# Macaron transformer block: four staging slots instead of two ahead of attention, and a row built in halves

**Trace summary.** The page is one execution under the profiler, slowest core; times in us unless marked ns, Lnnn a source line. Parts: engine busy times, 40 slices in busy tenths (PEclk is TensorE's granted clock), DMA queues, the critical chain, the costliest instruction groups (busy, mean ns, idle before and its releaser), DMA issues. The chain is left out here.

```text
span 2102.5 us, 17848 instructions; the slowest of 8 cores (2072.5 to 2102.5 us)
## 1 busy us (share of the span) xinstructions
PE 1555.8 (74%) x5640; PEld 417.7 (20%) x5640; DVE 566.0 (27%) x936; ACT 557.2 (27%) x615; POOL 96.2 (5%) x108
## 2 busy tenths in 40 slices
PE   3089999417758968698797977969797493599994
PEld 0022222102211212122121211212111130122221
DVE  3322211543230322314133141322401234411011
ACT  1221222010003343333333343333343002222220
POOL 0100000000100100000010000100000001000000
PEclk9588989658975878668585775867555697688886
DMA  7400000211021010200102001010000206000003
GB/s 236 126 0 0 1 0 1 61 40 38 23 64 27 11 40 1 51 1 11 41 1 51 0 19 32 10 32 1 21 0 0 80 13 188 1 1 0 1 0 160
DMA packets 63752, 72.69 MB, mean 35 GB/s; under 512 B 20487, under 2 KB 51351, under 8 KB 61614
## 3 DMA queue, kind: packets, MB, share of 16 engines
q1 hardware_dynamic: 63662, 71.54, 11.9%
HBM read 50.49 MB, written 12.58 MB: 30 GB/s over the span
## 5 line engine op out<-in xcount | busy, mean ns | idle before, releaser
L693 ACT ACTIVATE pt<-p_big 128x1024 bf16<-128x1024 f32 (+3 forms) x320 | 286.5, 895 | 588.6 <-PE p_big L654 332.9
L648 PE MATMUL p_big<-qgA,kgA 65*128 65x512 bf16 (+3 forms) x320 | 148.5, 464 | 124.9 <-ACT pt L693 66.3
L538 ACT ACTIVATE hb<-p_big 128x1024 bf16<-128x1024 f32 x128 | 130.9, 1024 | 331.6 <-PE p_big L461 329.7
L459 PE MATMUL p_big<-pb,v1b 128*128 128x512 bf16 x512 | 164.5, 405 | 14.8 <-DVE pb L496 14.8
L607 PE MATMUL p_big<-pt,v_pair 128*64 128x512 bf16 (+3 forms) x320 | 156.5, 489 | 0.0
L610 PE MATMUL p_big<-pt,v_pair 128*64 128x512 bf16 (+3 forms) x320 | 156.0, 488 | 0.0
L654 PE MATMUL p_big<-qgB,kgB 65*128 65x512 bf16 (+3 forms) x320 | 154.9, 484 | 0.0
L603 PE MATMUL p_big<-pt,ones_bf 128*1 128x512 bf16 (+3 forms) x320 | 153.6, 480 | 0.0
L599 PE MATMUL p_big<-pt,ones_bf 128*1 128x512 bf16 (+3 forms) x320 | 144.9, 453 | 0.3
L469 PE MATMUL p_big<-hb,u2b 128*128 128x512 bf16 x512 | 139.4, 397 | 4.7 <-ACT hb L538 4.7
L461 PE MATMUL p_big<-r_ones,r_b 1*128 1x512 bf16 x256 | 103.4, 404 | 0.0
(11 more groups left out here) (149 smaller groups left out, 1617.8 us busy)
## 6 DMA issues: line engine op xcount, KB each, us to landing
wstage<-u SPq DMA_DIRECT2D x40, 256.0 KB, 5.0
wstage<-v SPq DMA_DIRECT2D x40, 256.0 KB, 4.3
x<-xT SPq DMA_DIRECT2D x8, 1024.0 KB
outT<-x SPq DMA_DIRECT2D x8, 1024.0 KB, 10.2
wstage<-vw SPq DMA_DIRECT2D x16, 256.0 KB
vscr<-vb_s SPq DMA_DIRECT2D x32, 128.0 KB
v_pair<-vscr SPq DMA_DIRECT2D x8, 512.0 KB
wst<-ow SPq DMA_DIRECT2D x4, 1024.0 KB
```

Source lines behind the costliest of these rows:

```text
L459: tensor.matmul(psl, v1b[:, rc, 128 * fc:128 * (fc + 1)], pb[:, c % 2, rc, :], start=(rc == 0), stop=False)
L538: ACT.inc(scalar.activation(hb[:, 2 * (fp % 2):2 * (fp % 2) + 2, :], psl.rearrange("p (a b) -> p a b", a=2), AF.Gelu_apprx_tanh))
L648: mm = tensor.matmul(p_big[:, 0:w], kgA[:, ksl], qgA[:, lo:hi], start=True, stop=not first)
L693: ch["XA"].inc(scalar.activation(pt[:, :, i % 2, 0:w], p_big[:, 0:1024].rearrange("p (a b) -> p a b", a=2)[:, :, 0:w], AF.Exp))
```

**Timings so far.**

| | us |
|---|---|
| measured, median of 2 runs | 2110.3 (2088.66 to 2131.94) |
| the profiled execution's own time | 2104.04 |
| its span, slowest core (core 5) | 2102.5 |
| spans of the 8 cores | 2072.5 to 2102.5 |
| mean granted TensorE clock of the cores | 0.749 to 0.767 of full speed |
| TensorE busy with matmuls | 1555.8 (74%) |
| VectorE busy, ScalarE busy | 566.0 (27%), 557.2 (27%) |

**Computes.**

```python
x = x + 0.5 * ffn(layernorm(x), U1, V1, b1, U2, V2, b2)   # low rank 256, gelu, width 4096
x = x + attn(layernorm(x), Q_w, K_w, V_w, O_w, ...)       # 16 heads of 64, causal, softmax
x = x + 0.5 * ffn(layernorm(x), U1, V1, b1, U2, V2, b2)   # the same weights again
```

**Change tried.** The staging tile of the attention sublayer's loads becomes 2048 elements wide instead of 1024, so it has four slots: two for ScalarE, two for VectorE. The row of ones shrinks from 2048 to 1024 elements, and each of the two writes of `u_row` becomes two writes of 1024 elements. The FFN sublayers keep their own staging tile of 4096 elements (8 slots, shared by ScalarE, VectorE and GpSimd).

```diff
@@ -1018,9 +1018,10 @@
                 for h in range(2):
-                    ch["WS"].inc(vector.tensor_scalar(u_row[0:1, h, :], ones_sr[0:1, :],
-                                                      u_sc[0:1, 6 + h:7 + h], -1.0,
-                                                      OP.mult, OP.mult))
+                    for q2 in range(2):
+                        ch["WS"].inc(vector.tensor_scalar(
+                            u_row[0:1, h, 1024 * q2:1024 * (q2 + 1)], ones_sr[0:1, :],
+                            u_sc[0:1, 6 + h:7 + h], -1.0, OP.mult, OP.mult))
@@ -1058,7 +1059,7 @@
-                ct["ones_sr"] = mk(bctx, "ones_sr", [1, S], BF16)
+                ct["ones_sr"] = mk(bctx, "ones_sr", [1, 1024], BF16)
@@ -1089,7 +1090,7 @@
-                wstage0 = mk(vctx0, "wstage0", [128, 1024])
+                wstage0 = mk(vctx0, "wstage0", [128, 2048])
```

**Effect.** The kernel now needs 0.78% less time.

| | before | after |
|---|---|---|
| median | 2099.84 us (23 runs) | 2080.19 us (24 runs) |
| lowest, highest | 2082.28, 2137.59 | 2067.47, 2129.72 |
| span of the profiled execution, slowest core (core 5 in both) | 2102.5 | 2084.0 |
| mean span of its 8 cores | 2084.2 | 2065.2 |

The ratio of after to before is 0.9922, 95% interval 0.9897 to 0.9947; it is taken over undisturbed executions alone, leaving out those in which the cores of one die ran at a lower clock, so it is not the quotient of the medians. Of 2099.84 us that is 16.4 us less (11.1 to 21.6).

A forecast was written before the change was run, and what follows sets the result against it. The prediction took weight loads through two staging slots to bound the block ahead of attention: 10.6, 6, 3 and 3 us make about 23 instead of 38, 15 saved from 2104, so 2089 us, between 2066 and 2113.

The forecast's parts named there:

- What bounds the stage: Ahead of attention, after the layer norm's sums: only weight loads keep the block open, 38 us, as a two-slot latency chain.
- The floor of 0.96 us for a load: Weight loads with four slots: the DMA side sets the limit, 0.96 us each, read from 14 loads with eight slots.
- The 11 V loads left: V weight loads after the sums: two more are in before 404 us, so 11 remain, taking 10.6 us.
- The rest of the sum: Loads behind the V weights: half-size loads 6 us, row loads 3, first landing 3, within about 23 us instead of 38.
- Eight half-size loads: Weight loads ahead of attention: the 8 half-size ones, 11 us before the change, should take 6.
- Four loads of rows: Weight loads ahead of attention: the four row loads should take 3 us.
- a first landing: Weight loads ahead of attention: the first load's landing adds 3 us.
- All engines stand behind this block: Block ahead of attention: all engines wait for it, so the 15 us saved lie on the path.
- The short row of ones: Start of the block: the 1.79 us memset of the row of ones holds it up; up to 0.8 us less.
- The split writes: End of each head pair: two more short VectorE instructions, perhaps 0.3 us, off the path as TensorE still has work.
- The rival: TensorE's clock: a shorter idle stretch lowers it later, eating 15 us and more, giving 2115 us; slower had chance 0.03.
- The starting point: Whole kernel: earlier times 2088.66 and 2131.94 spread more than the 15 us gain; counted from the profiled execution's 2104 us.

**Why the prediction was right.**

The measured ratio, 0.9922, is 16.4 us; forecast were 15 us, and 2089 us in the range 2066 to 2113, with 2080.19 measured. The main cause is the number of weight loads in flight while everything else waits for them: from the end of the sums to the layer norm's first row operation the 8 cores took on average 39.0 us before and 22.9 after, 16.1 us less, and the measured times say that nothing behind gave it back. That 16.1 and 16.4 lie so close is in part luck, since the interval of the times is 11.1 to 21.6.

Step by step:

- **What bounds the stage.** The forecast said that nothing but the weight loads keeps the block open after the sums, as a chain of load, landing, cast, next load. That held. With four slots but again one load in flight per engine, the stretch took 35.5 us and the kernel measured 1.0007 of before (0.9977 to 1.0037), where the whole change measured 0.9922 (0.9897 to 0.9947). So in this stretch 3.5 us of the gain are the two loads more that are issued while the sums are formed, and 12.6 us the second load in flight per engine.
- **The floor of 0.96 us for a load** was read from the FFN's stage with eight slots. The 11 V loads left took 397.14 - 386.12 = 11.0 us, 1.00 each; 10.6 were forecast.
- **The rest of the sum** was right in total and not in its parts. Eight half-size loads were put at 6 us and took 404.47 - 397.14 = 7.3. Four loads of rows were put at 3 us and took 4.6, as long as before (4.7). Another 3 us for a first landing were added on top. Only 0.5 us passed from VectorE's first cast (385.62) to the next load (386.12), and all that follows is in the other terms, the landing of the last load in the 4.6 us. That the total agrees is luck, as the errors cancel: 23 forecast, 23.45 measured (0.5, 11.0, 7.3 and 4.6).
- **All engines stand behind this block**, so the gain moves the end one for one. Shown with a longer lever: with all casts of the stage on ScalarE, which no sums keep busy, the stretch fell from 39.0 to 5.3 us and the kernel took 0.9824 of before, 36.9 us less (32.5 to 41.0) for 33.7 saved there.
- **The short row of ones.** Its memset went from 1.79 to 0.94 us; the start of the block became 0.4 us shorter, and about 0.6 in the three other kernels with the short row, within the 0.8 forecast. With the row and the split writes alone the kernel took 1.0004 of before (0.9979 to 1.003).
- **The split writes** were put at 0.3 us more per pair, off the path, with a row of VectorE as the source that says nothing of TensorE. Both held. The writes of one pair took 1.40 us before (from 1507.13) and 1.66 after (from 1499.17), and these ended at 1500.83, while the last matmul of the pair started at 1503.66; in all eight places and on all 8 cores of the changed kernel's profile at least 1.4 us lay between the end of the last write and of TensorE's work. The eight head pairs took 985.8 us with them alone and 985.0 without, a difference well inside the scatter of the cores.
- **The rival**, that a shorter idle stretch lowers TensorE's clock later, did not come: in the kernel with 33.7 us less idle the granted clock behind the stage was 0.748, against 0.739 before, and its time fell by 36.9 us (32.5 to 41.0) where 33.7 were saved in the stage. For the change itself the profile has 0.734 there, and 0.738 without the two cores of which the last section tells.
- **The starting point** was said to be the larger uncertainty. The forecast counted from 2104 us; the 23 runs of before have a median of 2099.84, and that is about half of the 9 us by which 2089 lies above the measured 2080.19.

Why a second load in flight helps so much is in the waits. Timeline of the kernel before, core 5, casts on VectorE of what loads of 256 KB, 128 KB and 2 KB brought, with the wait for the load in brackets:

```profile
423.67 0.43 DVE L183 CAST wb<-wstage 128x512 bf16<-128x512 f32 x1 [2.93 <-DMA wstage<-vw]
...
437.87 0.29 DVE L183 CAST wkb<-wstage 128x256 bf16<-128x256 f32 x1 [2.42 <-DMA wstage<-kw]
...
441.25 0.41 DVE L183 CAST r_scv<-wstage 1x512 bf16<-1x512 f32 x1 [1.47 <-DMA wstage<-vb]
```

Half the bytes took 0.5 us off 2.9, and a row of 2 KB still costs 1.5. So most of a wait does not shrink with the bytes, and a second load in flight can hide that part; this reading is inferred from the three sizes and not tested by a run. The Trainium skill, DMA: Bandwidth & Descriptors, section Anatomy of one DMA, gives a DMA that GpSimd issues a fixed part of about 2.0 us, and on top of it a part that grows with the bytes; an estimate by its formula is 2.6 us for 256 KB, 2.3 for 128 KB and 2.0 for 2 KB. The loads here are issued from SyncE, and what the trace gives is VectorE's wait: with 2.93 and 2.42 us it comes near the estimate for the two large sizes, and with 1.47 us for the row it differs, where the measurement decides.

**What to carry to other kernels.**

When two engines cast what one queue loads, read how far apart the loads start and how long a cast waits for its load. Here loads started 1.66 us apart with one in flight per engine, and each cast waited about 3 us; elsewhere the same kernel, with eight slots, took 0.96 us a load. That gap said that more slots would help, and doubling them was worth 16 us. Then look at who frees the slots: SyncE issues in program order, and one slot that belongs to an engine still busy elsewhere stops the loads for the idle one too. Giving all casts to the idle engine on top of the four slots took the saving from 16.4 to 36.9 us. What it gives with two slots was not run, so how the 36.9 us divide between slots and engine is open.

**What the runs showed that was not expected.**

**ScalarE stood still for 21 us with casts to do.** In the changed kernel its cast at 389.96 us comes after 20.93 us of idle time that a load ended: that load stood in SyncE's program order behind one whose slot VectorE, busy with the sums, had not yet freed. With ScalarE casting all weights of the stage, all V weights were cast before the sums ended. The prediction counted only what happens behind the sums; the larger reserve lay beside them.

**Two cores of one execution were granted less clock.** In the changed kernel's profile, from the row operations' end to the first score matmul, core 5 took 204.3 us and core 4 195.0, the others 178.1 to 180.2; the projections of V run there. The windows view of core 0 and then that of core 5, with the granted clock third from the right:

```profile
470.00:500.00 30.00, 24.37 (x101) 8.83 (x104) 7.76 (x13) 0.00 (x0) 2.10 (x3) 1.00 0.11 36
500.00:530.00 30.00, 23.08 (x96) 8.17 (x98) 5.39 (x9) 0.00 (x0) 3.11 (x3) 1.00 0.07 22
```

```profile
470.00:500.00 30.00, 26.76 (x90) 8.79 (x91) 6.03 (x9) 0.00 (x0) 2.08 (x2) 0.78 0.11 36
500.00:530.00 30.00, 23.56 (x74) 6.96 (x72) 5.15 (x8) 0.00 (x0) 2.08 (x2) 0.72 0.05 18
```

In the second stretch core 5 ran 74 matmuls where core 0 ran 96 at full clock (granted 1.00, 2.4 GHz), and this put some 25 us back on the slowest core of that one execution, more than the change saved. It was no matter of the die: cores 6 and 7, on the same die as 4 and 5, were granted 1.00 in both stretches. None of the 24 core profiles of the three experiments has it (at most 181.1 us from the row operations' end to the first score matmul), and eight of these are of the kernel with the shortest idle stretch, 5.3 us. So a shorter idle stretch does not by itself bring it; one execution can't say more, and what causes it is open. It is why the spans of single cores must not be read as the change's effect here.
